# A two-block conditioned transformer on one core: attention scores from 32-row blocks instead of a zero-padded K, and another order of the start

## The diff under test

KBD and `move_k` are gone. Both kinds of scores read KT directly, one matmul for each head on its own block of rows: 27 rows for the maximum, 32 for the scores less the maximum. Each goes to one of four blocks of 32 rows; the two heads of a step write different PSUM banks, and `pair_x` and `pair_y` alternate the second scores of one sequence with the first scores of the next, on the other two blocks. Heads in Pr and nm are ordered by block. VectorE goes on copying KT, and Q and K of `split_qkv` stay two casts. VectorE reduces the first half of the next sequence's maximum at the end of a slot, and both halves of the values come behind the second transposes of Q. The start is written anew: modulation rows of the first three sequences are computed by TensorE straight into PSUM and read there by VectorE, the constants and conditioning are loaded from ScalarE's queue, and the first two sequences are advanced by hand. `keep_warm` adds matmuls on zeros in places. GpSimd's weight splitting works in pieces of 128 columns. The projection and the columns of `ada` use 128 rows with cleared padding.

```diff
-        KT = sb("KT", [P, 2, G * T], F32R)
+        KT = sb("KT", [P, 3, G * T], F32R)
-        KBD = sb("KBD", [P, 3, G, 4 * T], F32R)
-        nm = sb("nm", [P, H])
+        nm = sb("nm", [P, 2, H])
...
             for l in range(L):
                 for b in range(B):
-                    move_k(B * l + b)
+                    sp.wait_ge(kt_evac, B * l + b + 1)
...
+            def modulate_first(q):
+
+                k, bank = q % 2, first_mods_bank[q]
+                dve.wait_ge(stats_done, q + 1)
+                dve.wait_ge(mods_mm, q + 1)
+                link(nc.vector.scalar_tensor_tensor(out=h1m[:, k, :], in0=X[:, q, :], scalar=mv[:, k, 0:1],
+                                                    in1=bank[:, C:2 * C],
                                                     op0=ALU.subtract, op1=ALU.mult))
...
+                nc.vector.scalar_tensor_tensor(out=hf[:, k, :], in0=h1m[:, k, :], scalar=rstd[:, k:k + 1],
+                                               in1=bank[:, 0:C],
                                                op0=ALU.mult, op1=ALU.add).then_inc(h_ready, 1)
...
             def evac_kt(n):
                 dve.wait_ge(tk_done, n + 1)
-                if n >= 2:
-                    dve.wait_ge(kbd_in[(n - 2) % 3], 64 * ((n - 2) // 3 + 1))
-                nc.vector.tensor_copy(KT[:, n % 2, :], b6[:]).then_inc(kt_evac, 1)
+                if n >= 3:
+                    dve.wait_ge(s2_done[1], n - 2)
+                nc.vector.tensor_copy(KT[:, n % 3, :], b6[:]).then_inc(kt_evac, 1)
...
                 if 0 <= i - 2 < B:
                     normalise(n - 2)
+                if 0 <= i < B and (l > 0 or i > 0):
+                    neg_max(i, n, 1)
+                    split_max(n)
...
                 if 0 <= i + 2 < B:
                     low_qk(n + 2)
+                if 0 <= i and i + 1 < B:
+                    neg_max(i + 1, n + 1, 0)
...
+            def keep_warm(bank, times):
+
+                for _ in range(times):
+                    nc.tensor.matmul(bank[:], warm[:], warm[:].unsqueeze(1).broadcast_to([P, BANK // P, P]),
+                                     start=True, stop=True)
...
+            def rows_of(half, k, rows=HP):
+                return slice(HP * (2 * half + k), HP * (2 * half + k) + rows)
+
+            def max_scores(b, n, half, g):
+
+                for k in range(2):
+                    r, c = rows_of(half, k, 3 * D), slice(g * T, (g + 1) * T)
+                    last = nc.tensor.matmul(s1_bank(b, half)[:, k * BANK + g * T:k * BANK + (g + 1) * T],
+                                            Q1T[r, n % 2, c], KT[r, n % 3, c], start=True, stop=True)
+                if g == G - 1:
+                    last.then_inc(s1_done[half], 1)
+
+            def exp_scores(n, half, g):
+
+                for k in range(2):
+                    r, c = rows_of(half, k), slice(g * T, (g + 1) * T)
+                    last = nc.tensor.matmul(S2[:, k * BANK + g * T:k * BANK + (g + 1) * T], KT[r, n % 3, c], Q2T[r, c],
+                                            start=True, stop=True)
+                if g == G - 1:
+                    last.then_inc(s2_done[half], 1)
...
+            def pair_x(i, n):
+
+                if i == 1:
+                    pe.wait_ge(max_done[1], n)
+                pe.wait_ge(q2_evac, n)
+                if n > 1:
+                    pe.wait_ge(exp_done[1], n - 1)
+                if i < B:
                     pe.wait_ge(max_done[0], n + 1)
...
+                for g in range(G):
+                    exp_scores(n - 1, 0, g)
+                    if i < B:
+                        max_scores(i, n, 1, g)
+
+            def pair_y(i, n):
+
+                if i > 0:
+                    pe.wait_ge(exp_done[0], n)
+                if i + 1 < B:
+                    pe.wait_ge(kt_evac, n + 2)
+                    pe.wait_ge(q1_evac, n + 2)
+                    pe.wait_ge(max_done[1 if i > 0 else 0], n + 1)
+                for g in range(G):
+                    if i > 0:
+                        exp_scores(n - 1, 1, g)
+                    if i + 1 < B:
+                        max_scores(i + 1, n + 1, 0, g)
...
             def transpose_q2(b, n):
+                pe.wait_ge(kt_evac, n + 2 if b + 1 < B else n + 1)
+                if b == 0 or b >= B - 2:
+                    keep_warm(b6, 2)
                 pe.wait_ge(nm_done, n + 1)
...
+                if B - 2 <= i < B:
+                    pe.wait_ge(ht_evac, q0 + i + 4)
+                    keep_warm(b5, 3)
...
                 if 0 <= i - 2 < B:
                     transpose_o(n - 2)
-                if 0 <= i - 1 < B:
-                    scores_less_max(i - 1, n - 1, 1)
-                    values(i - 1, n - 1, 0)
+                if 0 <= i <= B:
+                    pair_y(i, n)
...
                 if 0 <= i - 1 < B:
-                    values(i - 1, n - 1, 1)
-
+                    for half in range(2):
+                        values(i - 1, n - 1, half)
+
+            pe.wait_ge(warm_ready, 1)
+            spare = fc1_bank[3]
+            keep_warm(spare, 9)
             pe.wait_ge(silu_done, 1)
...
+            first_mods(0)
+            first_mods(1)
             ada_columns(0)
+            keep_warm(spare, 2)
             pe.wait_ge(ident_ready, 1)
-            slot(0, -2)
-            slot(0, -1)
+            transpose_h(0)
+            keep_warm(spare, 2)
+            qkv(0, 0, 0, 0)
+            first_mods(2)
+            keep_warm(spare, 2)
+            transpose_k(0, 0, 0)
+            transpose_q(0, 0)
+            transpose_h(1)
+            first_scores(0)
```

More of the change, by code:

```diff
@@ L34, in dit_two_blocks @@
     HALF = H * T // 2
+    ODD = D + 1
     EPS = 1e-6
@@ L79, in dit_two_blocks @@
         mhalf = sb("mhalf", [P, 1])
+        neg_low = sb("neg_low", [P, 1])
         table = sb("table", [P, 1])
@@ L120, in dit_two_blocks @@
         wp_in = sem("wp_in")
-        mod1_first = sem("mod1_first")
-        mod1_first_mm = sem("mod1_first_mm")
+        mods_mm = sem("mods_mm")
+        mhalf_set = sem("mhalf_set")
+        wada_cleared = sem("wada_cleared")
+        wq_rest_ready = sem("wq_rest_ready")
         mod1_in = [sem(f"mod1_{b}_in") for b in (0, 2, 4)]
         mod2_in = [sem(f"mod2_{i}_in") for i in range(B // 2)]
-        kbd_in = [sem(f"kbd{i}_in") for i in range(3)]
         out_done = sem("out_done")
@@ L130, in dit_two_blocks @@
         cleared = sem("cleared")
+        warm_ready = sem("warm_ready")
+        wp_cleared = sem("wp_cleared")
         pool_cleared = sem("pool_cleared")
@@ L272, in load_mod2 @@
                 load_mods(MOD2, l, 2 * pair, 2 * pair + 2, 1, mod2_in[pair])
+            load(X[:, 0, :], x[0, :, :], x_in[0])
             load_ada(0, 0)
-            sp.wait_ge(cleared, 1)
-            load(cT[:, 0, :], cond_t[0:P, :], cond_in)
-            load(cT[0:R, 1, :], cond_t[P:C, :], cond_in)
+            sp.wait_ge(wada_cleared, 1)
             load(wada[0:R + 2, 0, 1, :], w_ada[0, P:, :], wada_rest_in[0])
-            load_ada(0, 1)
-            load(X[:, 0, :], x[0, :, :], x_in[0])
             sp.wait_ge(cleared, 2)
             load_qkv(0)
-            load(consts[:], marks, const_in)
+            load_ada(0, 1)
+            for k, (b0, b1) in enumerate(((1, FIRST_NORMS), (FIRST_NORMS, B))):
+                load(X[:, b0:b1, :], x[b0:b1, :, :].rearrange("b t c -> t b c"), x_in[k + 1])
+            sp.wait_ge(wada_cleared, 2)
             load(wada[0:R + 2, 1, 1, :], w_ada[1, P:, :], wada_rest_in[1])
@@ L335, in low_weights @@
             def low_weights(l, part, raw, w, n, hi, ready):
+                pieces = [slice(c, min(c + P, n)) for c in range(0, n, P)]
                 if part == 0:
                     pool.wait_ge(hi, 2 * l + 1)
-                    nc.gpsimd.tensor_scalar(split_lo[:, 0:n], split_hi[:, 0:n].bitcast(F32), low_row, 1.0,
-                                            ALU.mult, ALU.mult).then_inc(masked, 1)
+                    for c in pieces:
+                        last = nc.gpsimd.tensor_scalar(split_lo[:, c], split_hi[:, c].bitcast(F32), low_row, 1.0,
+                                                       ALU.mult, ALU.mult)
+                    last.then_inc(masked, 1)
                 elif part == 1:
@@ L343, in low_weights, with low_weights_first @@
                     pool.wait_ge(masked, masks[0])
-                    nc.gpsimd.tensor_tensor(w[:, 2, 0:n], raw[:, 1, 0:n], split_lo[:, 0:n], ALU.subtract)
+                    for c in pieces:
+                        nc.gpsimd.tensor_tensor(w[:, 2, c], raw[:, 1, c], split_lo[:, c], ALU.subtract)
                 else:
                     pool.wait_ge(hi, 2 * l + 2)
-                    nc.gpsimd.tensor_tensor(w[:, 1, 0:n], raw[:, 0, 0:n], w[:, 0, 0:n].bitcast(F32),
-                                            ALU.subtract).then_inc(ready, 1)
+                    for c in pieces:
```

(186 more changed lines are left out.)

85 lines of the change are left out of this document (38 added, 47 removed).

## The program it belongs to

```python
B, T, C = 8, 128, 144; H = 16; D = 9; FF = 576      # two such blocks, other weights
ada = silu(c) @ W_ada + b_ada                       # (8, 864)
shift1, scale1, gate1, shift2, scale2, gate2 = split(ada, 6)
h = layernorm(x) * (1 + scale1) + shift1
q, k, v = split(h @ W_qkv + b_qkv, 3)               # 16 heads of 9 channels
s = einsum('blhd,bmhd->bhlm', q, k) * D ** -0.5
o = einsum('bhlm,bmhd->blhd', softmax(s), v)
x = x + gate1 * (o @ W_proj + b_proj)
h = layernorm(x) * (1 + scale2) + shift2
x = x + gate2 * (gelu(h @ W_fc1 + b_fc1) @ W_fc2 + b_fc2)
```

## Baseline

| | |
|---|---|
| median of 3 runs | 210.96 us (208.35 to 211.09) |
| profiled execution | 211.03 us, span 209.2 us, mean granted TensorE clock 0.984 of full speed |
| busy: TensorE / VectorE / ScalarE / GpSimd | 184.5 (88%) / 124.7 (60%) / 119.4 (57%) / 100.5 us (48%) |
| chain that ended last | TensorE 69%, VectorE 14%, GpSimd 5%, issue 5%, ScalarE 4% |
| line 860, scores less the maximum | 256 matmuls, 36.4 us busy, 11% of the chain |
| line 836, scores for the maximum | 64 matmuls, 23.5 us busy, 8% of the chain |
| line 657, reduction to the maximum | 32 on VectorE, 39.0 us, 1223 ns each |
| line 467, exponential | 32 on ScalarE, 33.1 us, 1035 ns each |
| KBD filled from KT | 64 DMAs, median 2.1 us from issue to landing |

### Its profile

How to read it: one execution, slowest core, us unless ns; L and a number is a source line. 1 busy time by engine, 2 the same in 40 slices (tenths; PEclk the granted TensorE clock), 3 DMA queues, 4 the chain that set the end, 5 groups by cost and what they waited for, 6 DMA issues and landing times.

```text
span 209.2 us, 4627 instructions
## 1 busy us (share of the span) xinstructions
PE 184.5 (88%) x1592; PEld 150.1 (72%) x1592; DVE 124.7 (60%) x334; ACT 119.4 (57%) x249; POOL 100.5 (48%) x250
## 2 busy tenths in 40 slices
PE   0866579999999999997989889999999899988994
PEld 0245459888878776875778788888878686866994
DVE  6763365477798577454523677766887757434223
ACT  2224345685775675756634677578567556657230
POOL 8467744537683324473377624557853232632000
PEclk9999995799999999999999999999999999999999
DMA  4808422242353320140800212335233200000101
GB/s 119 256 24 280 118 50 54 66 102 73 99 119 115 97 53 0 49 146 2 265 3 9 67 27 52 91 110 129 56 94 94 79 15 0 3 0 2 42 17 56
DMA packets 19061, 15.88 MB, mean 76 GB/s; under 512 B 1870, under 2 KB 18646, under 8 KB 19038
## 3 DMA queue, kind: packets, MB, share of 16 engines
q1 hardware_dynamic: 19038, 15.58, 27.2%
HBM read 10.57 MB, written 0.81 MB: 54 GB/s over the span
## 4 chain that ended last, share of the span: by engine, by line
PE 69%; DVE 14%; POOL 5%; issue 5%; ACT 4%; DMA 1%; POOLq 0%; SPq 0%; DVEq 0%; ACTq 0%
PE S L860 11%; PE S L836 8%; PE bank L875 8%; PE S L918 7%; PE bank L936 7%; PE bank L901 6%; DVE nm L657 6%; PE bank L795 5%; PE bank L785 4%; PE bank L844 4%; PE bank L807 3%; PE bank L817 2%; PE bank L1027 2%; PE bank L887 2%; DVE QK L665 1%
## 5 line engine op out<-in xcount | busy, mean ns | idle before, releaser
L657 DVE TENSOR_REDUCE nm<-S 128x8 f32<-128x1024 f32 x32 | 39.0, 1223 | 10.5 <-PE S L836 9.6
L467 ACT ACTIVATE Pr<-S 128x1024 f32<-128x1024 f32 x32 | 33.1, 1035 | 10.2 <-PE S L860 10.2
L860 PE MATMUL S<-Q2T,KBD 128*128 128x128 f32 x256 | 36.4, 287 | 0.5 <-ACT Pr L467 0.5
L372 POOL TENSOR_TENSOR HS<-hf,HS 128x128 fp32r<-128x128 f32 x30 | 13.9, 462 | 45.3 <-ACT HS L430 45.3
L860 PEld LDWEIGHTS S<-Q2T,KBD 128*128 128x128 f32 x256 | 32.9, 200 | 1.3 <-ACT Pr L467 1.1
L836 PE MATMUL S<-KBD,Q1T 128*128 128x512 f32 x64 | 23.5, 456 | 0.5 <-DVE nm L657 0.5
L936 PE MATMUL bank<-w,GE 128*128 128x144 f32 (+1 forms) x160 | 22.7, 289 | 0.6 <-DVE HS L627 0.5
L918 PE MATMUL S<-HTM,w 128*128 128x512 f32 x80 | 23.1, 414 | 0.1
L936 PEld LDWEIGHTS bank<-w,GE 128*128 128x128 f32 (+1 forms) x160 | 21.1, 190 | 1.8 <-ACT GE L495 1.0
L875 PE MATMUL bank<-Pr,V 128*32 128x128 f32 x512 | 20.9, 281 | 0.0
L785 PE MATMUL bank<-ident_r,HS 128*128 128x128 f32 x96 | 14.4, 262 | 5.1 <-POOL HS L374 3.1
(11 more groups left out here) (102 smaller groups left out, 332.6 us busy)
## 6 DMA issues: line engine op xcount, KB each, us to landing
MOD<-ada_scratch SPq DMA_DIRECT2D x11, 432.0 KB, 3.9
KBD<-KT SPq DMA_DIRECT2D x64, 64.0 KB, 2.1
MOD<-ada_scratch SPq DMA_DIRECT2D x2, 864.0 KB, 5.7
wada<-in_w_ada SPq DMA_DIRECT2D x4, 216.0 KB, 3.3
raw<-in_w_fc SPq DMA_DIRECT2D x2, 288.0 KB
w<-in_w_fc SPq DMA_DIRECT2D x2, 288.0 KB
out_x<-X SPq DMA_DIRECT2D x8, 72.0 KB, 1.6
X<-in_x SPq DMA_DIRECT2D x1, 504.0 KB, 5.2
```

The costliest lines, as they stand in the source:

```text
L372: nc.gpsimd.tensor_tensor(hs[:, LO_A:LO_A + P], h[:, 0:P], hs[:, 0:P].bitcast(F32), ALU.subtract)
L467: nc.scalar.activation(Pr[:, half * HALF:(half + 1) * HALF], S2[:], ACT.Exp, scale=SCALE).then_inc(exp_done[half], 1)
L657: nc.vector.tensor_reduce(nm[:, half * H // 2:(half + 1) * H // 2], s1_bank(b, half)[:].rearrange("p (h t) -> p h t", t=T), AX.X, ALU.max, ...
L860: last = nc.tensor.matmul(S2[:, k * T:(k + 1) * T], KBD[:, n % 3, g, j * T:(j + 1) * T], Q2T[:, g * T:(g + 1) * T], start=True, stop=True)
```

## Measured

The kernel now needs 13.1% less time.

The kernel takes 182.70 us (median of 4, 181.86 to 182.72) against 211.03 us before: ratio 0.8685, 95% interval 0.860 to 0.877. The profiled execution spans 180.9 us instead of 209.2 us.

The account below looks back on a forecast made before the run. The prediction took TensorE to bound the attention stretches. From 211 us it subtracted 15 us for the slots and 8 us for the start, giving 188 us, range 177 to 201.

Parts of the forecast that it names:

- the start: Before the first scores: without K's transfer, two modulation-row rounds and the late second sequence, scores begin at 17 to 18 us, about 8 us gained.
- the overlap and its size: Attention scores: if row blocks overlap like the values' column blocks, 32 matmuls take about 1.15 us, relieving TensorE of 1.7 us a slot.
- not all of it lands: Attention slots: VectorE's and ScalarE's load and the round trip through the exponentials keep a slot at 6.5 us.
- the slots' gain: Attention stretches: slots fall from 7.49 to an estimated 6.5 us, about 15 us over 16 slots.
- nothing for the warming: Warming matmuls: they fall mostly into waits, so no gain was allowed for them.
- strongest way to a slower kernel: Attention scores: row blocks do not overlap, scores take 3.4 us a slot, about 219 us; slower by over 2% given 0.04.

## Looking back

### Why the prediction was right in its time, and wrong in two of its terms

The forecast was 188 us, 15 us from the slots and 8 us from the start. Measured: 182.7 us, within the range, 19.1 us from the slots, 8.05 us from the start, 1.2 us from MLP and tail.

**The main cause.** Score matmuls on different blocks of 32 rows overlap, and the new order lets both kinds of scores run together on all four blocks. Sixteen take 0.60 us; with all 128 rows for each, in otherwise the same kernel, they take 1.81 us, slots grow from 6.58 to 8.33 us, and the kernel takes 212.4 us, as long as before the change. A slot thus grows by 1.75 us for 2.42 us more of TensorE. At that rate the 1.67 us which the change takes from a slot (2.87 to 1.20 us) are worth 1.2 us; the six later slots of layer 0 gained 1.08 us each. The new scores in the old order did not bring this. There the two kinds mostly passed one after the other, eight on two blocks in 0.59 us, and at the high clock in layer 1 a slot took 7.73 us, against 7.92 us before and 6.41 us after the change. So the new scores gain little in a slot without the new order, and the new order gains nothing without cheap scores.

**Right: the overlap and its size.** The forecast took the price of a small matmul from the values, whose column blocks pass at 36 ns each, and expected 1.15 us a slot. It was 1.20 us. The Trainium skill, page "TensorEngine Tiling (Array Packing)", section "Key Properties", says that different tiles can run weight loads and matmuls in parallel; the trace agrees, with 0.60 against 1.81 us.

**Right in size, and in part in its reason: not all of it lands.** The forecast put a slot at 6.5 us because of VectorE's load and the round trip through the exponentials; it is 6.58 us, with VectorE's reductions in the chain of waits and its busy share at 84% in layer 1. It did not name GpSimd, whose layer norm and weight splitting set the pace in other slots: its share of the chain rose from 5% to 18%.

**Wrong: the slots' gain, 15 us for 19.1 us.** One steady slot of 7.49 us, in which TensorE followed on TensorE, stood for all. The very next one took 8.08 us, because the chain waited there for VectorE's reduction and splitting of the maximum (59.02 to 61.87 us). The six later ones of layer 0 took 7.67 us each, those of layer 1 7.75 us. The first took 9.55 us at a granted clock of 0.64; it is now 5.18 us at 1.00, a gain of 4.37 us that the forecast had at 1 us. Without the warming matmuls it took 6.88 us at 0.50, so that 1.70 us of this gain are theirs.

**Wrong: nothing for the warming.** Without its 42 matmuls on zeros the changed kernel takes 190.65 us, 8.0 us more by the medians and 6.2 us by the ratios to the kernel before, with a granted clock of 0.50 in its first slot. Added to the kernel before, 41 of them gain nothing (212.46 us), and its first slot stays at 0.64. Of the kernels tried, only the changed one gained by them.

**Right in size by luck: the start.** 8 us were forecast from the transfer of K, the modulation rows and the second sequence, with the first scores at 17 to 18 us. They came at 14.70 us, 11.0 us earlier than before, and 8.05 us of this were left at the second transposes. With the scores alone changed, the second transposes started at 27.81 us instead of 29.79 us, so the transfer and KBD gave 2.0 us. The whole change without warming reached them at 24.89 us, so the new order gave 2.9 us. The warming, put at nothing, gave the other 3.2 us, to 21.74 us; what the forecast counted came to 4.9 us.

**What the forecast did not see.** Its strongest way to a slower kernel was that row blocks do not overlap, 219 us. That price was about right (113 ns measured for 105 ns assumed), but it did not happen. The greater danger was the clock: the scores alone, in the old order, made the kernel slower, 249.5 us, because TensorE stayed at 1.2 GHz through layer 0. Warming matmuls in the same places of the slots did not cure that order (257.0 us). So the new scores pay only together with the new order; the warming adds to that, but without it the change still took 190.65 us. Which part of the new order keeps the clock high stays open.

### What to carry to other kernels

Short contractions laid on separate row blocks of the array can beat a zero-padded full-height operand (here 1.20 us of scores a slot for 2.87 us), without the copy that builds it. Take the price of a small matmul from a tiled one already in the trace, and see that the order releases work for all blocks at once: on two of four blocks most of the gain was gone. After such a change look first at how long an unchanged matmul takes in each stretch: if its time has doubled, the clock ate the gain. Sum a gain over all stages with their own times, since one steady slot understated the others.

### What the runs showed of the hardware that was not expected

Eight matmuls of 32 rows on two row blocks took 0.59 us, sixteen on four blocks 0.60 us, and sixteen of all 128 rows 1.81 us: the count of blocks at work set the pace.

A busy TensorE is not a fast one. With the scores alone changed it was busy for 79.58 of 80 us and stayed at the low level. It was at the high level only after the first MLP matmuls, on 128 rows: four of them took 2.08 us at 116.18 us and 1.15 us at 120.52 us.

The granted clock in the rows can read full speed while the matmuls run at half: with the scores alone changed 1.00 in that 80 us stretch, with 1.81 us for four QKV matmuls that took 1.05 us in layer 1. The Trainium skill, page "TensorE: Matmul & The Clock Gate", section "Seeing it yourself", warns that clock events in traces are not always reliable; this trace agrees.

By the records, matmuls on free row blocks started ahead of ones issued earlier for a busy block: with four of one kind issued before four of the other, they started alternately, 0.01 to 0.02 us apart (51.53 to 51.57 us). The Trainium skill, page "TensorE: Matmul & The Clock Gate", section "The mechanism", says that matmuls keep the order of issue; the records here show otherwise, and the measurement decides.
